# Second attention: the row minimum of the second unit goes ahead of the low queries of head pairs 2 and 3 on VectorE

**Profile.** The page is one execution under the profiler, slowest core; times in us unless marked ns, Lnnn a source line. Parts: engine busy times, 40 slices in busy tenths (PEclk is TensorE's granted clock), DMA queues, the critical chain, the costliest instruction groups (busy, mean ns, idle before and its releaser), DMA issues.

```text
span 194.3 us, 2984 instructions; the slowest of 8 cores (190.3 to 194.3 us)
## 1 busy us (share of the span) xinstructions
PE 171.8 (88%) x1065; PEld 118.3 (61%) x1065; DVE 115.3 (59%) x307; ACT 115.8 (60%) x218; POOL 44.0 (23%) x49
## 2 busy tenths in 40 slices
PE   7966999757458999998999999999899999999793
PEld 2413354335236555564999998688777676646692
DVE  0499987899993220029331415497866757373884
ACT  3429795877896865946636366647776565415530
POOL 4022582489933000000384411000000000000000
PEclk9996555555555555999999999999999999999998
DMA  6869900000000600037650000025200000000000
GB/s 131 245 156 317 366 24 0 2 5 0 0 0 3 241 2 3 0 116 273 144 108 0 0 0 3 3 54 135 54 3 0 0 3 0 0 3 2 0 0 27
DMA packets 4118, 11.78 MB, mean 61 GB/s; under 512 B 488, under 2 KB 1800, under 8 KB 3464
## 3 DMA queue, kind: packets, MB, share of 16 engines
q1 hardware_dynamic: 3816, 10.80, 19.1%
q10 hardware_dynamic: 288, 0.80, 1.6%
HBM read 9.09 MB, written 0.13 MB: 47 GB/s over the span
## 4 chain that ended last, share of the span: by engine, by line
PE 64%; DVE 13%; ACT 12%; DMA 4%; issue 4%; POOL 1%; ACTq 0%; DVEq 0%; POOLq 0%
PE ps L105 16%; PE ps L1110 7%; PE ps L1372 6%; PE ps L662 6%; ACT e1all L852 4%; PE ps L1349 4%; DMA queries<-in_queries 4%; PE ps L574 4%; PE ps L624 4%; PE ps L116 4%; DVE minv L994 2%; PE ps L538 2%; PE ps L1336 2%; DVE bst L1034 2%; PE ps L1337 1%
## 5 line engine op out<-in xcount | busy, mean ns | idle before, releaser
L574 PE MATMUL ps<-K,Q 24*128 24x512 f32 x32 | 17.7, 672 | 8.3 <-ACT e1all L852 7.2
L852 ACT ACTIVATE e1all<-ps,minv 128x512 f32<-128x512 f32 x32 | 20.2, 691 | 6.7 <-DVE minv L994 6.5
L105 PE MATMUL ps<-XnTp,W1p 128*128 128x256 f32 x150 | 22.0, 291 | 0.6 <-ACT XnTp L1139 0.5
L1438 ACT ACTIVATE e1all<-e1all,mn 128x768 f32<-128x768 f32 x16 | 15.0, 937 | 11.5 <-DVE mn L1529 11.3
L1034 DVE BATCH_NORM_STATS2 bst<-e1all 128x6 f32<-128x512 f32 x32 | 20.5, 681 | 1.2 <-ACT e1all L852 1.1
L994 DVE TENSOR_REDUCE minv<-ps 128x2 f32<-128x1024 f32 x16 | 19.3, 1219 | 2.6 <-PE ps L574 2.6
L116 PE MATMUL ps<-zeros 128*128 128x512 bf16 x75 | 19.8, 412 | 1.2 <-DVE zeros L953 1.2
L105 PEld LDWEIGHTS ps<-XnTp,W1p 128*128 128x128 f32 x150 | 18.9, 189 | 1.7 <-ACT XnTp L1139 1.0
L1145 ACT ACTIVATE e1all<-ps,late 128x256 f32<-128x256 f32 x32 | 12.5, 472 | 10.1 <-PE ps L105 10.1
L574 PEld LDWEIGHTS ps<-K,Q 24*128 24x128 f32 x32 | 7.3, 291 | 16.6 <-ACT e1all L852 11.6
L438 POOL TENSOR_TENSOR W1p<-W1raw,W1p 128x512 fp32r<-128x512 f32 (+1 forms) x10 | 15.5, 1545 | 0.8
(11 more groups left out here) (221 smaller groups left out, 322.8 us busy)
## 6 DMA issues: line engine op xcount, KB each, us to landing
W1raw<-in_eW SPq DMA_DIRECT2D x2, 1024.0 KB, 17.3
W<-in_eW SPq DMA_DIRECT2D x2, 1024.0 KB, 13.7
W1raw<-in_up SPq DMA_DIRECT2D x1, 1152.0 KB, 6.1
e1all<-in_wod SPq DMA_DIRECT2D x1, 832.0 KB, 9.6
e2all<-in_wqkv SPq DMA_DIRECT2D x1, 768.0 KB, 11.6
Kc<-e2all SPq DMA_DIRECT2D x2, 384.0 KB, 4.4
keys<-in_keys ACTq DMA_DIRECT2D x1, 516.5 KB, 6.2
Kc<-Kc SPq DMA_DIRECT2D x1, 384.0 KB, 3.9
```

Source lines behind the costliest of these rows:

```text
L105: mm = nc.tensor.matmul(out, lhsT(i), rhs(j), start=(n == 0), stop=(n == len(PASSES) - 1))
L574: mm = nc.tensor.matmul(ps[:, 2 * (h % 2) + q, :], t["Q1"][base:base + ROWS, quad, q * P:(q + 1) * P], t["K1"][base:base + ROWS, quad, :], ...
L852: a = nc.scalar.activation(t["e1"][h % NE1ST][:, q, :], ps[:, 2 * (h % 2) + q, :], ACT.Exp, scale=-1.0, bias=t["minv"][h // GH][:, h % SID ...
L1438: nc.scalar.activation(e, e, ACT.Exp, scale=-1.0, bias=t["mn"][:, u % 2:u % 2 + 1], accum_out=t["den1"][:, u:u + 1]).then_inc(s["e_ready"], 1)
```

**Timings so far.**

| what | value |
|---|---|
| time, median of 3 runs | 197.01 us (196.9 to 197.55) |
| time of the profiled execution | 196.12 us |
| span of its slowest core (core 4) | 194.3 us |
| spans of the eight cores | 190.3 to 194.3 us |
| TensorE matmul busy | 171.8 us (88%) |
| VectorE busy | 115.3 us (59%) |
| ScalarE busy | 115.8 us (60%) |
| TensorE's share of the chain that ended last | 64% |

**Computes.**

```python
def _L1_xattn_ref(x, latents, mask, Wq, Wkv, Wo, ...):
    scale = DIM_HEAD ** (-0.5)
    xn = layernorm(x, ln_x_g, ln_x_b)
    ln = layernorm(latents, ln_l_g, ln_l_b)
    q = ln @ Wq
    kv = jnp.concatenate([xn, ln], axis=1) @ Wkv
    k, v = jnp.split(kv, 2, axis=-1)
    ...
    sim = jnp.einsum('bhid,bhjd->bhij', q * scale, k) * scale
    sim = jnp.where(full_mask[:, None, None, :], sim, max_neg)
    attn = jax.nn.softmax(sim, axis=-1)
    out = jnp.einsum('bhij,bhjd->bhid', attn, v)
    ...
    out = out @ Wo
    return layernorm(out, ln_o_g, ln_o_b)
```

**Change tried.** VectorE runs `row_min(1)` before `job(EARLY - 1)`, which is job 2, the low queries of head pairs 2 and 3; before, the two stood the other way round. No instruction is added or taken away, and no other engine's order changes.

```diff
         job(n)
     second_pair()
     row_min(0)
+    row_min(1)
     job(EARLY - 1)
-    row_min(1)
     job(EARLY)
     for u in range(UNITS):
         c, r, q = u // 4, u // QT % 2, u % QT
```

**Forecast.** The prediction took TensorE to set the pace where the change acts. The earlier exponentials and VectorE's added idling both fell into slack, so the path's sum was 0 us: 197.0 us, range 196.4 to 197.6.

**Outcome.** New time over old: 0.9895, so faster.

In the first comparison the changed kernel took 194.49 us (median of 6 executions, 194.3 to 196.5) against 196.95 us for the kernel before (median of 6, 196.52 to 197.55). The ratio is 0.9895, with a 95% interval of 0.9852 to 0.9938. It did not last: when the same changed kernel was timed again, unaltered, the ratio was 0.9998 (0.9946 to 1.0051).

What follows compares the result with a forecast made beforehand.

Steps and rivals of the forecast that it cites:

- No wait of TensorE is removed: Scores of unit 3, at 131.55 us, do not wait for unit 1's row minimum; 0 us change on the path.
- the way to a slower kernel that the prediction named: Later low queries and keys delay DMA moves, scores of unit 8 wait; 197.7 us, slower by over 0.3% at chance 0.16.
- The minimum moves forward by some 1.2 us: On VectorE, unit 1's row minimum runs from about 128.7 to 129.65 us, some 1.2 us earlier.
- slack as forecast: Unit 1's exponentials start up to 0.75 us earlier, but their transposes stand behind unit 3's scores on TensorE, ending at 132.79.
- VectorE pays some 0.15 us: New VectorE idling of some 0.15 us delays low keys and first copy; 0.52 us idle before the 133.31 copy swallows it.
- 0.7 us of slack between the minimum and the scores that need it: Before the change, unit 1's row minimum ends near 130.84 us and unit 3's scores start on TensorE at 131.55.
- The sum: Effects on the TensorE path total 0 us, so no change; chance 0.66 for within 0.3%.

**Why the prediction was right in its mechanism and wrong in its time.**

**The main cause of the measured outcome is TensorE's granted clock in the first attention, not the change.** In some executions one or more of the eight cores get the upper clock (2.4 GHz) back at about 77 us instead of 67 to 70 us, and the kernel's time is that of the slowest core. The profiles show the late rise itself; in the other executions a mean clock of 0.84 stands for it. Taking all executions of both kernels that list the clocks of their cores: without such a late core the kernel before took 193.7 to 195.15 us (15 executions, median 194.53) and the changed one 194.14 to 194.61 us (7, median 194.34). With one, they took 195.44 to 197.54 us (33) and 195.38 to 197.61 us (10), and the changed one once 209.12 us, when four cores of one die fell to 0.744 to 0.818. The share of executions without a late core is 15 of 48 before and 7 of 18 after, which is no difference that these numbers can tell. The first comparison, 196.95 against 194.49 us, had drawn four executions without a late core out of six for the changed kernel, while all six of the kernel before took 196.52 us or more, above every execution without a late core. Timed again, the changed kernel came to 0.9998 (0.9946 to 1.0051) of the kernel before. And from the latent transposes, ahead of the change, to the end of the span the two kernels take the same 72.0 us in every profile.

The Trainium skill has a rule that bears on this: "TensorE: Matmul & The Clock Gate", section "Part 1: The HAM clock gate", says that what watches TensorE's activity runs freely and does not restart with a kernel, so the moment of a transition shifts from run to run. The traces agree that it shifts with the program unchanged: core 4 got the upper clock back near 77 us in one execution of the kernel before and near 68 us in another. The Trainium skill's figure there, 500 ns either way, is for the rise that follows the start of sustained matmuls; the rise here, in the middle of the kernel, came up to about 10 us apart, so that figure does not carry over to it. The measured price is 2.2 us of span for a rise 7.4 us later.

The steps of the prediction, one by one:

- **No wait of TensorE is removed: right.** The scores of unit 3 start 4.97 us after the run of 22 matmuls begins, with the change and without. From the latent transposes to the end of the span all cores of both kernels take 72.0 us, to within 0.2 us. So the way to a slower kernel that the prediction named, later DMA moves that hold up the scores of unit 8, did not come about either.
- **The minimum moves forward by some 1.2 us: right,** 1.26 us. The exponentials of unit 1 were expected up to 0.75 us earlier and came 0.86 us earlier, and that fell into slack as forecast.
- **VectorE pays some 0.15 us, which a later idle time swallows: right.** The low keys start 0.15 us later, and the idle time of 0.52 us ahead of the second copy shrank to 0.35 us.
- **0.7 us of slack between the minimum and the scores that need it: right.** With the minimum moved behind the low keys instead, it came 0.89 us later and these scores waited 0.23 us, which makes about 0.66 us of slack. The transposes of unit 1 waited another 0.20 us, and the stage grew by about 0.55 us: what a real change of the path looks like here.
- **The time, 197.0 us within 196.4 to 197.6: wrong, and here the step failed.** The sum was the time of the kernel before plus 0 us. Its first term took three times of the kernel before, 196.9 to 197.55 us, for the level of that program, and gave the draw of the clock from execution to execution no term at all. The profiled execution of the kernel before, on record with 196.12 us, lay below that range already. The profile before already showed two of eight cores at a clock of 0.838 and 0.839, with spans of 194.3 and 194.1 us against 190.3 to 192.0 on the rest. Without those two cores the same execution would have ended near 192.0 + 1.8 = 193.8 us. For a change that does nothing at all the range had to reach down to 194 us. That the first six executions of the changed kernel came out 2.5 us lower is luck of the draw, and not a gain that the prediction missed.

What stays open: why a given core gets its clock back late. Eight dummy matmuls added ahead of the place where the clock rises did not settle it: 8 of 10 executions then had a late core, against 11 of 18 without them. That all six first executions of the kernel before took 196.52 us or more needs no cause of its own: with a late core in 33 of 48 executions, six in a row are to be expected about one time in ten, if the executions are taken as independent.

**What to carry to other kernels.**

Before two medians of an eight-core kernel are compared, look at the span and the granted clock of each core: one core with a late clock sets the time, and three to six executions can all fall on one side. Look at what sets the longest executions apart before leaving them out: without six of twelve, all with a late core, the kernel before came out at 0.9931 of itself, while the medians of all executions gave 1.003. Compare executions whose cores have the same clocks, and compare the stage that was edited from a mark ahead of it to the end; here that stretch repeats to 0.3 us while the total moves by almost 4 us. A gain that lies ahead of the edit in the trace is not the edit's.

**What the runs showed of the hardware.**

The granted clock stood at 0.50 or 1.00, with means between only in the stretches where it changed. The same program, on cores of one chip in one execution, got the upper level back about 10 us apart (before the change core 0 near 67 us, core 4 near 77). That alone moves the kernel by about 1%: 2.2 us of span for a rise 7.4 us later.

The late rise is not drawn from a smooth spread. Worked out from the mean clocks of the 1 us stretches in which it fell and rose, the lower level began between 14.3 and 18.2 us on the 40 cores of the five profiles without the dummy matmuls, and it lasted about 51.2 us on 19 of them, 54.6 on 13 and 61.4 on 8, with no value between. To these three belong mean clocks near 0.865, 0.858 and 0.84. The moment of the fall alone does not decide which: with a fall near 15.3 us one core came to 54.6 us at the lower level (0.64 over 15 to 16, then 0.55 over 69 to 70) and another to 61.4 (0.65 over 15 to 16, then 0.63 over 76 to 77). So the executions of this kernel gather around two levels of time, without and with a core of the longest kind.
